# A two-layer kernel: new engine orders, semaphore waits and PSUM banks in the attention loop of layer 0

**Profiler page.** One profiled execution on the slowest core, in us unless ns is written; L12 is line 12 of the kernel. 1 busy time (PEld: TensorE's weight loads), 2 busy tenths in 40 slices (PEclk: granted clock), 3 DMA queues, 4 the chain that ended last, 5 costly groups with the idle time before them and its releaser, 6 DMA issues.

```text
span 1543.9 us, 20760 instructions
## 1 busy us (share of the span) xinstructions
PE 1196.7 (78%) x6836; PEld 728.0 (47%) x6836; DVE 806.7 (52%) x2040; ACT 499.8 (32%) x1129; POOL 630.2 (41%) x708
## 2 busy tenths in 40 slices
PE   2448766776655789839999999999995389999991
PEld 1235545553443456524555554655654145555550
DVE  2255677667654122232565666554644346565655
ACT  1123223332222355502334333234241033434440
POOL 0155668666865245541323354344135312222220
PEclk8678777877777799956999999778785599999996
DMA  7555336533511622220110120110001341111105
GB/s 266 130 138 134 90 92 147 149 97 83 140 32 45 218 74 71 57 66 20 38 41 17 44 61 22 42 32 22 21 25 37 84 134 37 34 39 32 39 20 172
DMA packets 96046, 117.27 MB, mean 76 GB/s; under 512 B 11176, under 2 KB 81320, under 8 KB 92984
## 3 DMA queue, kind: packets, MB, share of 16 engines
q1 hardware_dynamic: 86984, 97.46, 23.2%
q0 software_dynamic: 8704, 17.97, 3.7%
q10 hardware_dynamic: 256, 0.53, 0.2%
HBM read 85.35 MB, written 32.17 MB: 76 GB/s over the span
## 4 chain that ended last, share of the span: by engine, by line
PE 45%; issue 4%; DVE 3%; DMA 1%; ACT 1%; POOL 1%; SPq 1%; another core or an unknown queue 1%; POOLq 0%; DVEq 0%; ACTq 0%
PE bank L1915 8%; PE bank L2157 5%; PE bank L2054 4%; PE bank L1901 4%; PE bank L2100 4%; PE bank L1925 2%; PE bank L2107 2%; PE bank L2137 2%; PE bank L2126 2%; PE bank L2066 2%; PE bank L1909 2%; PE bank L2139 2%; PE bank L2122 1%; PE bank L2171 1%; PE bank L1704 1%
## 5 line engine op out<-in xcount | busy, mean ns | idle before, releaser
L1142 POOL DMA_INDIRECT slots<-pay,slot x128 | 137.5, 1074 | 76.2 <-issue 75.9
L1157 POOL DMA_INDIRECT y<-region,xin x80 | 76.8, 960 | 198.2 <-ACT region L1498 177.8
L1915 PE MATMUL bank<-wgl,rows 128*128 x288 | 139.0, 605 | 5.8 <-ACT rows L1481 5.8
L960 DVE TENSOR_REDUCE rows<-bank 128x4 f32<-128x512 f32 x128 | 79.5, 684 | 103.4 <-PE bank L2054 98.5
L1180 POOL TENSOR_TENSOR region<-region 128x512 f32<-128x512 f32 x64 | 92.5, 1450 | 63.5 <-DVE region L847 53.0
L1481 ACT ACTIVATE rows<-bank 128x256 f32<-128x256 f32 x216 | 81.4, 385 | 108.1 <-PE bank L1909 92.2
L1157 POOL DMA_INDIRECT y<-hh,region x64 | 61.3, 957 | 123.4 <-ACT hh L1498 108.8
L1777 PE MATMUL bank<-consts,region 128*128 128x128 f32 x512 | 96.2, 354 | 17.5 <-POOL region L1180 17.3
L1777 PEld LDWEIGHTS bank<-consts,region 128*128 128x128 f32 x512 | 89.9, 263 | 36.9 <-POOL region L1180 27.7
L721 DVE TENSOR_TENSOR rows<-bank,w0uv 128x512 f32<-128x512 f32 x72 | 49.7, 691 | 95.8 <-PE bank L1915 70.0
L1617 ACT ACTIVATE w0uv<-bank 128x512 f32<-128x512 f32 x128 | 66.1, 603 | 103.5 <-PE bank L2107 87.4
(11 more groups left out here) (317 smaller groups left out, 2543.6 us busy)
## 6 DMA issues: line engine op xcount, KB each, us to landing
region<-vrdram SPq DMA_DIRECT2D x16, 1024.0 KB
region<-vrdram SPq DMA_DIRECT2D x32, 512.0 KB, 6.4
xin<-slots SPq DMA_DIRECT2D x80, 65.0 KB
region<-slots SPq DMA_DIRECT2D x64, 65.0 KB
wgl<-in_wgl SPq DMA_DIRECT2D x1, 4096.0 KB
rows<-y SPq DMA_DIRECT2D x8, 512.0 KB, 4.1
wgl<-y SPq DMA_DIRECT2D x8, 512.0 KB, 7.8
xres<-x SPq DMA_DIRECT2D x12, 256.0 KB, 2.3
```

The source lines that it names most:

```text
L960: V.tensor_reduce(maxg[:, t, g * QD:g * QD + HG], bank[g].rearrange("p (h k) -> p h k", h=HG), axis=AX, op=ALU.max).then_inc(S["c_mx"], 1)
L1142: p.indirect_dma_start(io["slots"], bass.IndirectOffsetOnAxis(ap=slot_of(l, b)[:, k, t:t + 1], axis=0), pay_of(l, b)[:, k, t, :], None).th ...
L1157: p.indirect_dma_start(io["y"], bass.IndirectOffsetOnAxis(ap=xins[par][:, h, k, P + 1:P + 2].bitcast(U32), axis=0), bYs[par][:, h, k, :], ...
L1915: ins = M(bank[k][:, :], bT[:, k, tile(c)], wgl[:, bass.ds(ex_of[h][k], 1), c, :].squeeze(1), start=c == 0, stop=c == FC - 1)
```

**Timings so far.**

| quantity | before |
|---|---|
| median time of three runs | 1553.59 us |
| profiled execution, device time | 1545.7 us |
| profiled execution, span | 1543.9 us |
| mean granted TensorE clock | 0.829 |
| PE busy, whole span | 1196.7 us (78%) |
| DVE busy, whole span | 806.7 us (52%) |
| POOL busy, whole span | 630.2 us (41%) |
| ACT busy, whole span | 499.8 us (32%) |
| 58 to 450 us, the units of the eight batches: PE, DVE, ACT, POOL busy | 260.93, 254.67, 114.48, 254.93 us |
| 450 to 510 us, the tail of the stage: PE, DVE, ACT, POOL busy | 25.25, 25.63, 13.15, 27.56 us |

**Reference program.**

```python
x = L0_attn_x                                    # (8, 512, 128)
h = _layernorm(x, axis=-1) * (1 + ca) + sa
# attention: a recurrence
x_shift = jnp.pad(x, ((0, 0), (1, 0), (0, 0)))[:, :Tc]
dd = sigmoid(tanh(einsum('btd,ed->bte', x_shift, ddlerp_w)))
lerp = lambda mix: x * m + x_shift * (1.0 - m)   # m = mix + dd * (1 - mix)
r, k, v = proj(lerp(mix_r), r_w), proj(lerp(mix_k), k_w), proj(lerp(mix_v), v_w)
g = silu(proj(lerp(mix_g), g_w))
w = -softplus(-proj(lerp(mix_w), w_w)) - 0.5
state = state * exp(w_t)[..., None] + k_t[..., None] * v_t[..., None, :]   # 16 heads of 8 x 8, 512 steps
o_t = einsum('bhkv,bhv->bhk', state, r_t)
out = per_head_norm(o) * gn_weight + gn_bias
x = x + ga * einsum('btd,ed->bte', out * g, out_w)
# MLP: shared expert and the choice of 2 of 8 experts
h = _layernorm(x, axis=-1) * (1 + cb) + sb
xn = layernorm(h); top 2 of softmax(xn @ gate_w.T)
out = silu(h @ sWg) * (h @ sWu) @ sWd + sum_e w_e * expert_e(h)
```

**Change tried.** The loop runs 14 steps (i from -3 to 10) in place of one front and 10 steps. `step` now has a new sequence on all five engines. It holds, beside the units of batch i: the first layer norm of batch i+3, transpose, decision, lerp and value projection of batch i+2, the other projections of batch i+1, the work of batches i-1 and i-2 as before, and on GpSimd the second half of the scatter of batch i-3. The head variance moves to the end of step i. The PSUM banks of decision, value, receptance, key and shared expert change; the third layer norm has its own statistics tiles; the store of `xres` isn't waited for in each step; the row groups are reloaded in the order 0, 2, 1. Waits that the new orders need are added.

```diff
+        FIRST, LATEST = -3, 3
...
-            front(0)
-            for i in range(NB + 2):
+            for i in range(FIRST, NB + LATEST):
                 step(i)
... SyncE
+                n, a, b, c = i + 3, i + 1, i - 1, i - 2
+                if ok(n):
+                    load_first(n)
+                if ok(b):
+                    load_second(b)
+                if ok(a):
+                    store_value(a)
+                if ok(b):
+                    load_gate(b)
+                if ok(a):
+                    store_reception(a)
+                    load_rows(a, 0)
+                if ok(c):
+                    store_second(c)
+                if ok(a):
+                    load_rows(a, 2)
+                    load_rows(a, 1)
... VectorE: the whole new order (calls of one step; "if ok(...)" left out)
-  unit 0(i), stats_first(i+1), router 0(i-2), head_variance(i-1), unit 1, shared_product 0, 1(i-2), router 1(i-2), shift(i+1), unit 2, lerp(i+1), head_norm(i-1), place(i-2), unit 3, 4, stats_second(i-1), unit 5, gate(i+1), unit 6, stats_third(i-1), unit 7
+  unit 0(i), router 0(i-2), unit 1, head_norm(i-1), shared_product 0(i-2), unit 2, 3, 4, 5, router 1(i-2), shift(i+2), stats_second(i-1), unit 6, 7, place(i-2), shared_product 1(i-2), stats_first(i+3), lerp(i+2), stats_third(i-1), head_variance(i), gate(i+1)
... GpSimd
-  received 0(i), norm_first(i+1), gated_out(i-1), gated_shared(i-2), head_rsqrt(i-1), received 1, 2, gated_y(i-1), received 3, norm_second(i-1), scatter 0(i-2), received 4, decay(i+1), received 5, scatter 1(i-2), received 6, third norm(i-1), received 7, scattered(i-2)
+  head_rsqrt(i-1), received 0(i), scatter 1(i-3), gated_out(i-1), gated_y(i-1), received 1, 2, 3, gated_shared(i-2), received 4, 5, norm_second(i-1), received 6, scattered(i-3), decay(i+1), received 7, scatter 0(i-2), norm_first(i+3), norm_third(i-1)
... TensorE
-  up 0(i-2), accumulate 6(i-1), up 1(i-2), accumulate 7(i-1), rank(i-2), first_T(i+1), accumulate 0(i), decide(i+1), heads_T(i-1), accumulate 1, values(i+1), accumulate 2, attended(i-1), keys(i+1), accumulate 3, down(i-2), second_T, back(i-1), accumulate 4, 5
+  reception, key, gate(i+1), rank(i-2), heads_T(i-1), accumulate 0(i), decay(i+1), first_T(i+2), attended(i-1), up 1(i-2), accumulate 1, 2, 3, 4, decide(i+2), accumulate 5, second_T(i-1), accumulate 6, back(i-1), accumulate 7, down(i-2), first_logits, up 0(i-1), value(i+2)
... ScalarE
-  silu 0(i-2), squares(i-1), silu 1(i-2), norm_first(i+1), exp(i-2), modulate_first, decide(i+1), scale_heads(i-1), value, reception(i+1), attended(i-1), key, decay, gate_tanh(i+1), shared(i-2), norm_second, modulate_second, routed_rows(i-1)
+  value(i+1), silu 0(i-2), reception(i+1), scale_heads(i-1), key, decay(i+1), exp(i-2), modulate_first(i+2), attended(i-1), silu 1(i-2), decide(i+2), norm_second(i-1), gate_tanh(i+1), modulate_second, routed_rows(i-1), squares(i), shared(i-2), norm_first(i+3), routed_again(i-1)
... banks
-                A.activation(tT, bank[0][:, :], ACT.Tanh).then_inc(S["a_t"], 1)
+                A.activation(tT, bank[4][:, :], ACT.Tanh).then_inc(S["a_t"], 1)
-                A.activation(vS, bank[4][:, :], ACT.Copy).then_inc(S["a_vS"], 1)
+                A.activation(vS, bank[2][:, :], ACT.Copy).then_inc(S["a_vS"], 1)
-                A.activation(rS, bank[0][:, :], ACT.Copy).then_inc(S["a_rS"], 1)
+                A.activation(rS, bank[3][:, :], ACT.Copy).then_inc(S["a_rS"], 1)
-                A.activation(kSs[b % 2], bank[1][:, :], ACT.Copy).then_inc(S["a_kS"], 1)
+                A.activation(kSs[b % 2], bank[4][:, :], ACT.Copy).then_inc(S["a_kS"], 1)
-                V.tensor_tensor(a_sb[:, c, :], s_sb[:, c, :], bank[2 * c + 1][:, :], ALU.mult).then_inc(S["b_a"], 1)
+                V.tensor_tensor(a_sb[:, c, :], s_sb[:, c, :], bank[1][:, :], ALU.mult).then_inc(S["b_a"], 1)
...
             def first_T(b):
                 if b:
-                    t_.wait_ge(S["a_gs"], b)
+                    t_.wait_ge(S["a_kS"], b)
```

More of the change, by code:

```diff
@@ L156, in build @@
         mgd = late[:, 11, 0:P]
-        nbf, nb2 = late[:, 11, P:P + NT], late[:, 11, P + NT:P + 2 * NT]
+        nbf, nb2, veps3, rstd3 = (late[:, 11, P + i * NT:P + (i + 1) * NT] for i in range(4))
+        stats3, mv3 = (late[:, 11, P + i * NT:P + j * NT].rearrange("p (t n) -> p t n", t=NT) for i, j in ((4, 10), (10, 12)))
         s_sb = late[:, 12:14, :]
@@ L347, in group, with recurrent_rows @@
             return 0 if j < 4 else 1 if j < 6 else 2
-        def recurrent_rows(front, step):
-            front(0)
-            for i in range(NB + 2):
+        def recurrent_rows(step):
+            for i in range(FIRST, NB + LATEST):
                 step(i)
@@ L420, in load_x, with load_first, load_second, load_gate @@
                 sp.dma_start(xa, xsrc[a]).then_inc(S["load_a"], 16)
-            def store_rows(a):
+            def load_first(a):
                 if a:
-                    sp.wait_ge(S["a_scan"], (a - 1) * DH + 1)
+                    sp.wait_ge(S["a_xh1"], a)
+                    settled(sp)
+                    load_x(a)
+            def load_second(b):
+                if b:
+                    sp.wait_ge(S["a_owg"], b)
+                if b >= 2:
+                    sp.wait_ge(S["st_x0"], 16 * (b - 1))
+                settled(sp)
+                sp.dma_start(Xs[b % 2], xsrc[b]).then_inc(S["load_b0"], 16)
+                sp.dma_start(mrow[:, M_GA, :], io["mods"][0, b, M_GA * P:(M_GA + 1) * P].partition_broadcast(P)).then_inc(S["load_b0"], 16)
+            def load_gate(c):
+                if c:
+                    sp.wait_ge(S["a_swg"], c)
+                    settled(sp)
+                sp.dma_start(mgd, io["mods"][0, c, M_GB * P:(M_GB + 1) * P].partition_broadcast(P)).then_inc(S["load_d"], 16)
+            def store_value(a):
+                if a >= 2:
+                    sp.wait_ge(S["a_pr"], (a - 1) * DH)
                 sp.wait_ge(S["a_vS"], a + 1)
@@ L484, in step @@
                     load_rows(a, 1)
[L485 to L488, removed]
+            recurrent_rows(step)
+            sp.wait_ge(S["st_x0"], 16 * NB)
+            settled(sp)
             def one(ap, b):
@@ L877, in stats_third @@
                 v.wait_ge(S["a_h2"], b + 1)
-                ln_stats(h2_of(0, b), "a_st3", b)
+                if b:
+                    v.wait_ge(S["a_rs3"], 2 * b)
+                ln_stats(h2_of(0, b), "a_st3", b, stats3, mv3)
             def shared_product(b, c):
                 v.wait_ge(S["b_su"], b * FC + c + 1)
-                V.tensor_tensor(a_sb[:, c, :], s_sb[:, c, :], bank[2 * c + 1][:, :], ALU.mult).then_inc(S["b_a"], 1)
[L885 to L889, removed]
+                if b:
+                    v.wait_ge(S["b_y"], b)
+                V.tensor_tensor(a_sb[:, c, :], s_sb[:, c, :], bank[1][:, :], ALU.mult).then_inc(S["b_a"], 1)
             def step(i):
-                a, b, c = i + 1, i - 1, i - 2
+                n, m, a, b, c = i + 3, i + 2, i + 1, i - 1, i - 2
                 if ok(i):
                     unit(i, 0)
-                if ok(a):
-                    stats_first(a)
                 if ok(c):
                     router(0, c, ROUTE_EPS, 0)
-                if ok(b):
-                    head_variance(b)
                 if ok(i):
                     unit(i, 1)
[L903 to L912, removed]
                 if ok(b):
@@ L915, in step @@
                 if ok(c):
-                    place(0, c)
+                    shared_product(c, 0)
                 if ok(i):
+                    unit(i, 2)
                     unit(i, 3)
                     unit(i, 4)
+                    unit(i, 5)
+                if ok(c):
+                    router(0, c, ROUTE_EPS, 1)
+                if ok(m):
+                    shift(m)
                 if ok(b):
@@ L922, in step @@
                 if ok(i):
[L923 to L926, removed]
                     unit(i, 6)
+                    unit(i, 7)
+                if ok(c):
+                    place(0, c)
+                    shared_product(c, 1)
+                if ok(n):
+                    stats_first(n)
+                if ok(m):
+                    lerp(m)
                 if ok(b):
@@ L930, in step @@
                 if ok(i):
-                    unit(i, 7)
-            recurrent_rows(front, step)
+                    head_variance(i)
+                if ok(a):
+                    gate(a)
+            recurrent_rows(step)
             tables(0)
@@ L1208, in head_rsqrt, with norm_third @@
                     link(G_.tensor_tensor(gy, gy, ga_, ALU.mult))
+            def norm_third(b):
+                if b:
+                    p.wait_ge(S["r_sorted"], b)
+                ln_scale("a_st3", "a_rs3", b, veps3, mv3, rstd3)
             def gated_y(b):
                 p.wait_ge(S["a_y1"], b + 1)
+                p.wait_ge(S["a_gs"], b + 1)
                 G_.tensor_tensor(y1, y1, gss[b % 2], ALU.mult).then_inc(S["a_y"], 1)
```

(143 more changed lines are left out.)

133 lines of the change are left out of this document (53 added, 80 removed).

**Forecast.** The prediction took a chain of norms and projection over four in-order engines to bound each step; seven shorter steps save about 46 us, the front costs about 3, net 43: 1553.6 - 43 = 1511 us, range 1476 to 1552.

**Effect.** The edit saved 4.6% of the run time.

The changed kernel took 1468.86 us in the median of four runs (1468.16 to 1481.02); beside it the kernel before took 1551.28 us (1531.17 to 1556.38). The ratio is 0.9537, 95% interval 0.9484 to 0.9591: 4.6% faster, about 72 us (the medians lie 82.4 us apart; the ratio isn't their quotient). The two profiled executions differ by 77.1 us in their spans (1543.9 and 1466.8 us).

A forecast was written before the change was run, and what follows sets the result against it.

The forecast's parts named there:

- Where the change acts, and whether it reaches the end: Stage from about 40 to 510 us: experts start only when all rows are scattered, so its saving should reach the end.
- What bounds the step: Each step of about 49 us: bound by head norm, projection, second and third layer norms, zigzagging over four in-order engines.
- The size: Stage before the experts: eight equal steps of about 49 us; seven steps 6 to 7 us shorter, about 46 us.
- The new cycle and the floor: Changed step: own cycle from head norm's root to variance 33 to 36 us, VectorE floor 36, steps 42 to 43.
- The front 3 us longer, the tail unchanged: Stage's ends: front about 3 us longer, unit 0 of batch 0 standing behind batch 1's lerp; last batch's tail stays.
- The way to end slower: Accumulations 6 and 7 and late row loads wait for batch i-1's layer norms: steps 51 us, about 1568 us; slower 0.15.

**Why the prediction was right in kind and low in size.**

**Main cause of the measured gain.** The changed kernel is 4.6% faster, and the whole gain lies in the stage before the experts. The stage was set by a chain that closes from one batch to the next: root of the second norm, last products, squares, head variance, head norm, output projection, second norm. One turn, which is one full step (of batches 3 to 6, where nearly all the work of the loop is present), took 51.2 us in the kernel before and 44.4 us in the changed one. The change takes work that isn't part of this chain out from between its links, on every engine together, and starts the next batches' projections earlier. Each of the four parts that were tried is needed: with only the scatter put back between the second norm's root and the last products the ratio to before went from 0.9537 to 0.9889, with only the third norm put back in front of unit 7 to 0.9941, with only the head variance put back a step later to 0.9684, with only the look-ahead undone to 0.9703. In traces of these four kernels the experts' first matmul came 59.1, 64.7, 34.4 and 45.2 us later than in the changed kernel. These losses add up to far more than the gain, which is 76.6 us by the same measure, so they are not shares of it: each brings back a way round the loop that makes full steps of 47 to 54 us. The other side of it: the scatter moved alone in the kernel before brought nothing (0.9996), and scatter and third norm together 0.7% (0.9929). Not shown is what the other parts bear: the new PSUM banks, the order of the row loads, the third norm's own statistics tiles, the store that isn't waited for, and the orders of TensorE and ScalarE apart from the look-ahead were never undone by themselves.

**Where the change acts, and whether it reaches the end** (forecast: the experts wait for the whole stage, so it does). Right: their first matmul moved from 511.77 to 435.18 us, 76.6 us, and the spans differ by 77.1.

**What bounds the step** (forecast: the chain that zigzags over four in-order engines, not an engine's sum of work). Right, and shown by three runs that each put back one order on one engine (scatter, third norm, head variance) and lost 34 to 65 us. The forecast named head variance, head norm, projection and two layer norms. It missed the scatter, which on GpSimd stood between two links and was 12 us of the 51.2 us turn, and it missed that two ways of nearly one length ran there: with the scatter alone moved nothing was gained, as unit 7 still waited behind the third norm's statistics.

**The size** (forecast: "eight equal steps" of about 49 us, and "seven steps of 6 to 7 us less, about 46 us"). This is the step that failed. For the full steps the number was good: 6.9 us less each. But 49 us was an average over steps of 39 to 54 us. The first three lost 28.1 us in place of 20, the step from batch 6 to 7 lost 16.0, and the last batch's units, which the sum of seven steps left out, 14.9. From first to last scan that is 79.8 us and not 46. The look-ahead bears on the beginning: with it undone the first step took 38.9 us, with it 29.2. It bears on part of the step from batch 6 to 7 (54.1 us before, 46.4 with the look-ahead undone, 38.1 in the changed kernel). The last batch's units gained mostly by something else: they took 41.7 us before, 30.5 with the look-ahead undone, 40.2 with the third norm put back in front of unit 7, and 26.8 in the changed kernel. Before, VectorE idled 5.8 us there in front of the third norm's statistics, with unit 7 standing behind them. Net of 3 us for the front the forecast took 43 us off, to 1511 us; measured were 72 us by the ratio, and the median of 1468.86 us lies 7 us under the low end of the range.

**The new cycle and the floor** (forecast: a cycle of 33 to 36 us, a floor of 36 us on VectorE, steps of 42 to 43). The cycle is 44.4 us. Two things were not in the estimate: the gated product stands behind half of the scatter (it starts 9.5 us after the head norm, 3.8 us before), and VectorE was held for 8.18 us in front of the second norm's statistics in each of the three full steps (see the last section). In one of them the rows for these statistics were ready at 278.04 us, and VectorE came to them at 283.52 us.

**The front 3 us longer, the tail unchanged.** The front became 1.1 us longer. From the last scan to the experts' first matmul it was 68.0 us and is 70.1 us.

**The way to end slower** (forecast: accumulations 6 and 7 and the late row loads wait for the layer norms, steps of 51 us). It didn't come about in the changed kernel, where VectorE's wait for row loads fell from 27.5 to 5.0 us, and its wait in front of each full step from about 1.1 us to none. It isn't far away: with GpSimd's scatter put back alone the full steps took 52.3 to 53.5 us, and GpSimd waited 8.17 us for a load that SyncE issues behind those row loads.

**A rival, TensorE's clock.** From 60 to 400 us the mean granted clock was 0.77 of 2.4 GHz before and is 0.85 now, a mixture of the two levels of 1.2 and 2.4 GHz in both. It isn't the main cause: with the scatter put back alone it was still 0.82, with full steps as long as before (52.3 to 53.5 us against 50.0 to 52.6). Whether the higher clock added something to the gain isn't shown.

**What to carry to other kernels.**

When several in-order engines pass a batch around, look for the chain that closes from one batch to the next and write down one turn from start to start. Its sum is the step whichever way you take, so it proves nothing; but it shows where the time lies. Ask of each engine's order what stands between two links and doesn't belong to them. Expect nothing of moving one such piece as long as another way of the same length remains, and judge a move both ways: alone in the old order and taken back from the new one. And time the first and last steps of a pipeline one by one: they carry less work, and an average over all steps hides what a deeper look-ahead does to them.

**What the runs showed of the hardware.**

VectorE's busy time rose by 23.7 us over the whole kernel (806.7 to 830.4 us) with the same 2040 instructions. Three instances of one tiny instruction hold it. One line's instructions in the changed kernel, and that instruction in the timelines of VectorE and, below, what GpSimd did then:

```profile
L630 DVE SCALAR_TENSOR_TENSOR rsm<-rsm,ex x16: 165/407/8184, 145.4 to 1121.9; 128x4 f32<-128x4 f32 x16
```

```profile
273.87 8.18 DVE L630 SCALAR_TENSOR_TENSOR rsm<-rsm,ex 128x4 f32<-128x4 f32 x1
```

```profile
273.96 1.25 POOL L1230 TENSOR_TENSOR rows<-rows 128x512 f32<-128x512 f32 x1
275.19 3.70 POOL L1192 TENSOR_TENSOR region<-region 128x512 f32<-128x512 f32 x3
278.85 0.72 POOL L1204 TENSOR_TENSOR rows<-wshd,wgl 128x256 f32<-128x256 f32 x1
279.54 2.48 POOL L1192 TENSOR_TENSOR region<-region 128x512 f32<-128x512 f32 x2
```

An operation on 4 columns, with two inputs from SBUF, took 8.18 us: from 273.87 to 282.05, while GpSimd ran seven products back to back from 273.96 to 282.02. The other two, at 184.85 and 229.47 us, ended in the same way. The traces of three experiments hold nine more of 8.2 us: one with the look-ahead undone, five with the head variance moved back a step, three with the third norm in front of unit 7. All twelve began 0.1 us before a GpSimd product and ended within 0.03 us of the end of the run of products that followed. In the kernel before the same instruction took 409 ns at most.

A run of GpSimd products without gaps isn't enough for that. With the scatter put back alone, the instruction took 0.98 us at most. One instance there, and what GpSimd did:

```profile
246.88 0.97 DVE L630 SCALAR_TENSOR_TENSOR rsm<-rsm,ex 128x4 f32<-128x4 f32 x1
```

```profile
245.65 2.17 POOL L1230 TENSOR_TENSOR rows<-rows,wgl 128x512 f32<-128x512 f32 x1
247.79 3.71 POOL L1192 TENSOR_TENSOR region<-region 128x512 f32<-128x512 f32 x3
```

It began 1.23 us into a product, ended with it (247.85 and 247.82 us), and GpSimd went on at once. The changed kernel has such instances as well, of 0.97 us at 317.50 and 356.07 us. So this instruction was held for the whole run when it began 0.1 us before one of its products, and for the product then running when it began in the middle of one. Why the two differ isn't shown; no run was made for it.

By the Trainium skill, page "SBUF — State Buffer", section "SBUF: two separate sides", VectorE and GpSimd share a pair of ports under an exclusive lock: when a VectorE operation with two SBUF inputs meets a GpSimd operation that reads SBUF, the one that starts second "fully blocks" until the other is finished. The 0.97 us of the last rows agree with it. The 8.18 us don't: by that rule the block would have ended at the latest with the product that began 0.09 us after the instruction, at 275.21 us, after 1.3 us. There the measurement decides, and it was seven GpSimd instructions and not one.

The lesson for reading: a busy time can hold a wait. These 8 us a step appear in no list of waits, only in the longest duration of a line whose median is 407 ns.
